# The FFN input pass of a graph and FFN kernel without the zero products behind TensorE's transposes

## What was changed

The constant, the zero tile, its PSUM bank, GpSimd's zeroing of it and both groups of four products go. Nothing else is touched.

```diff
-FILLERS = 4
...
-        filler, ps_f = T.sb("filler", [P, 512], BF16), T.ps("pf")
...
             def _(pool):
                 pool.memset(tiny[:, :], EPS * EPS)
-                pool.memset(filler[:, :], 0.0)
                 pool.memset(xr[:, :, :, :], 0.0).then_inc(cleared, 1)
...
-
-                def fill():
-
-                    for _ in range(FILLERS):
-                        pe.matmul(ps_f[:, :], filler[:, 0:P], filler[:, :], start=True, stop=True)
 
                 def send_back(q):
...
                         mm.then_inc(back, 1)
-                    fill()
 
                 def turn(q):
...
                         mm.then_inc(turned, 1)
-                    fill()
```

## The program it belongs to

```python
h = jax.nn.elu(_batch_norm(h, g2, beta2))          # end of the graph network
x = x + h
z = _layernorm(x, axis=-1)[None]                   # then a second layer norm in the FFN:
xn = (z - mu) * jax.lax.rsqrt(var + EPS) * gamma + beta
logits = jnp.einsum('bsd,de->bse', xn, Wr) + br    # 256 features to 8 experts
```

## The kernel as it stood

| | |
|---|---|
| time, median of 3 | 7819.01 us (7817.83 to 7819.31) |
| the profiled execution: its time / its span | 7814.09 us / 7812.3 us |
| mean granted TensorE clock over the span | 0.873 |
| TensorE matmuls busy, share of the span | 4617.4 us, 59% |
| VectorE busy | 4737.8 us, 61% |
| ScalarE busy | 1597.3 us, 20% |
| GpSimd busy | 4909.0 us, 63% |
| the filler products in the trace | 200, from 6616.6 to 6778.3 us |

### Its profile

How to read it: one execution, slowest core, us unless ns; L and a number is a source line. 1 busy time by engine, 2 the same in 40 slices (tenths; PEclk the granted TensorE clock), 3 DMA queues, 4 the chain that set the end, 5 groups by cost and what they waited for, 6 DMA issues and landing times. The chain is left out here.

```text
span 7812.3 us, 158820 instructions
## 1 busy us (share of the span) xinstructions
PE 4617.4 (59%) x24533; PEld 3706.4 (47%) x24534; DVE 4737.8 (61%) x12100; ACT 1597.3 (20%) x6879; POOL 4909.0 (63%) x5135
## 2 busy tenths in 40 slices
PE   4423444444444666666666656666666665799993
PEld 3323333333334444444444444444444443589993
DVE  8643222222223777777777777777777787764445
ACT  4400000000002111111111141111111112553331
POOL 0167777777774777777777727777777775025552
PEclk9999999999999787778777777877778787799997
DMA  6401111111113555555555535555555554412226
GB/s 228 158 23 44 29 31 29 29 29 29 29 29 89 132 140 139 138 139 139 139 137 138 135 104 140 139 138 139 139 139 138 137 140 119 132 64 70 70 70 225
DMA packets 523646, 830.85 MB, mean 106 GB/s; under 512 B 147580, under 2 KB 374015, under 8 KB 516149
## 3 DMA queue, kind: packets, MB, share of 16 engines
q0 software_dynamic: 219840, 518.83, 25.4%
q1 hardware_dynamic: 260958, 274.56, 11.7%
q10 hardware_dynamic: 42006, 30.02, 1.2%
HBM read 727.57 MB, written 84.14 MB: 104 GB/s over the span
## 5 line engine op out<-in xcount | busy, mean ns | idle before, releaser
L809 POOL DMA_INDIRECT gat_rows<-gat_table,gat_idx x3096 | 2939.0, 949 | 1003.6 <-issue 901.0
L935 PE MATMUL gat_ps_sum<-gat_msg,gat_hot 128*128 128x260 f32 x6336 | 2182.7, 504 | 1074.4 <-DVE feat L955 1070.7
L935 PEld LDWEIGHTS gat_ps_sum<-gat_msg,gat_hot 128*128 128x128 f32 x6336 | 1501.7, 249 | 1442.1 <-DVE gat_msg L991 1100.7
L809 POOL DMA_INDIRECT gcn_rows<-gcn_table,gcn_idx x1614 | 1561.5, 967 | 840.5 <-issue 519.7
L935 PE MATMUL gcn_ps_sum<-gcn_rows,gcn_hot 128*128 128x64 f32 x3328 | 810.5, 426 | 1245.5 <-issue 679.2
L935 PEld LDWEIGHTS gcn_ps_sum<-gcn_rows,gcn_hot 128*128 128x128 f32 x3328 | 740.6, 328 | 1326.0 <-issue 866.5
L955 DVE SCALAR_TENSOR_TENSOR feat<-gcn_ps_sum,in_first,feat 128x64 f32 x416 | 118.0, 284 | 1434.2 <-PE gcn_ps_sum L935 1431.0
L918 PEld LDWEIGHTS gat_ps_near<-gat_tab,gat_hot_t 128*128 128x128 bf16 x6336 | 260.9, 102 | 745.0 <-issue 503.6
L918 PE MATMUL gat_ps_near<-gat_tab,gat_hot_t 128*128 128x24 bf16 x6336 | 296.3, 178 | 431.9 <-DVE gat_hot L967 427.4
L967 DVE TENSOR_TENSOR gat_hot<-gat_count,mod_t 128x512 f32<-128x512 f32 x792 | 539.5, 681 | 1.2
L991 DVE TENSOR_TENSOR gat_msg<-gat_rows,gat_ps_as 128x1024 f32<-128x1024 f32 x396 | 479.0, 1210 | 49.0 <-issue 47.9
(11 more groups left out here) (378 smaller groups left out, 6513.4 us busy)
## 6 DMA issues: line engine op xcount, KB each, us to landing
gat_mod<-mod_now SPq DMA_DIRECT2D x792, 128.0 KB
gat_ahead<-gat_table SPq DMA_DIRECT2D x6144, 1.0 KB
gi_mods<-mod_rows SPq DMA_DIRECT2D x52, 1024.0 KB, 4.6
gcn_ahead<-gcn_table ACTq DMA_DIRECT2D x3200, 0.2 KB
gcn_ahead<-gcn_table SPq DMA_DIRECT2D x3200, 0.2 KB
gat_rows<-gat_table,gat_idx POOLq DMA_INDIRECT x3096
gat_ahead<-gat_table ACTq DMA_DIRECT2D x3072, 1.0 KB
gcn_rows<-gcn_table,gcn_idx POOLq DMA_INDIRECT x1614, 2.4
```

The lines of the kernel that those rows point to most:

```text
L809: pool.indirect_dma_start(B["rows"][:, j, k, :], None, table, bass.IndirectOffsetOnAxis(ap=B["idx"][:, j, k:k + 1], axis=0)).then_inc(rows ...
L935: mm = pe.matmul(B["ps_sum"][b][:, 0:width], B["hot"][:, j, k, :], rhs, start=(k == 0), stop=(k == CH - 1))
```

## Timing with the edit

New time over old: 1.0017, so close to no change.

The kernel became slower by a small, clear amount: 7832.37 us (median of 20, 7823.12 to 7838.65) against 7818.92 us (median of 20, 7815.10 to 7824.61), a ratio of 1.0017 with a 95% interval of 1.001 to 1.0023. That is 13.5 us.

What follows compares the result with a forecast made beforehand. The prediction took TensorE and VectorE as both full in the pass's steady middle, with VectorE limiting any gain, and a serial ring in the tail. Terms -1 + 2 - 7 - 0.5 = -6.5 us gave 7812.5 us, range 7803 to 7824.

Steps and rivals of the forecast that it cites:

- -1 us for the steady part: Steady middle of the pass: some 14 quads gain 0.1 us each without fillers, if the clock stays; VectorE limits the gain.
- +2 for clock dips: Steady part: new gaps of about 1.6 us a quad bring clock dips, costing 0 to 5 us, likeliest 2.
- -7 for the tail: Last six quads, a serial ring: fillers leave its path, saving about 9 us, or about 5 at low clock; 7 taken.
- -0.5 for the start: Ahead of ScalarE's start: GpSimd's zeroing of the filler adds about 0.5 us to the gain.
- but TensorE is then full, which brought the clock back within about 5 us before: Steady part: after a dip to half clock, full work on TensorE was expected to restore the clock within about 5 us.
- the cost of a quad at half clock: Steady part: a quad's TensorE work without fillers takes 6.94 us at half clock, 1.6 us over VectorE's pace.
- The rival named as strongest: Clock stays at half through 14 steady quads, +1.6 us each, less 5 in the tail: +17 us, 7836 us; chance 0.05.

## Review

### Why the prediction was wrong

**The main cause.** Without the filler products TensorE ran the steady part of the pass at half clock, 1.2 GHz, for 40 and then 48 us in which it was full of the pass's own work, 6.72 us a quad, where a quad before had taken 5.46 us, paced by VectorE (busy for 97% of that time). That made the front, the stretch from the pass's first transpose to VectorE's last join, 139.0 us long instead of 126.0, and that is 13.0 of the 13.5 us between the medians. Five runs show it: filler products behind either one of the two kinds of transposes gave 126.2 and 125.8 us; the same products cut from 512 to 8 columns gave 136.6; full ones in the opening quads alone gave 139.4; and with no filler but half of the score products left out, so that a quad at half clock took 5.20 us, the stretch was 126.1.

**The sum.** The prediction said -1 us for the steady part, +2 for clock dips, -7 for the tail, -0.5 for the start: 7812.5 us, a range of 7803 to 7824. Measured were 7832.37, outside the range and on the other side of before, though still within 0.2% of it, the class to which 0.90 was given.

**The step that failed: "but TensorE is then full, which brought the clock back within about 5 us before".** That the clock would dip was right, and so was the cost of a quad at half clock: 6.94 us were forecast, 6.72 measured. But a full TensorE wasn't enough to bring the clock back within 5 us. Without fillers the engine was busy for 40.00 of 40 us with transposes and scores and stayed at 0.50, and then for 48 us again; with fillers in the opening quads only, it stayed there for 68 us. The returns within 5 us that the prediction had read from the trace before all had filler products in them. They were taken for the effect of a full TensorE.

The fillers aren't the only way back, though. Without any, the clock was up at 6651.03 behind 3.5 us of transposes; with half of the scores left out it was back 3.3 us after a fall (6705.40 to 6708.70); and in the run with fillers in the opening only, the same groups of work brought it back after 68 us one time and after 3.3 us another. With fillers behind send_back it took 3.25 to 5.2 us. So the runs show that in the front the clock came back within about 5 us where long fillers ran, and sometimes only after 40 to 68 us without them. They don't show why.

The prediction had also read the dip itself from one stretch of five us (clock 0.66, 3.76 us of work). In the three stretches of five us ahead of it TensorE worked for 2.0 to 2.5 us only, and the clock was at 1.00 in each. This is the last of them:

```profile
6630.00:6635.00 5.00, 2.03 (x12) 1.20 (x12) 4.67 (x13) 4.04 (x7) 0.00 (x0) 1.00 0.37 114
```

**What the step cost.** For the steady stretch the prediction had -1 and +2 us, together +1; the front came to +13.0. From the ninth to the twenty-fifth send_back, 16 quads took 87.4 us before and 101.9 after. Twelve of them ran at half clock for 6.73 us each, against a mean of 5.46 before: +15.2. The other four gave back 0.7. The opening up to the ninth added 0.8 us, and VectorE's lag behind the last transposes shrank from 3.4 to 1.2 us: 15.2 - 0.7 + 0.8 - 2.2 = 13.1 us.

The Trainium skill, in "TensorE: Matmul & The Clock Gate", section "HAM oscillation — how this bites in real kernels", describes a kernel in which a DMA wait of 3 to 5 us between groups of products lets the clock fall, so that the next group starts cold. The trace agrees as to a fall at a wait, though a shorter one (1.79 us for VectorE, then transposes at half clock). It differs in what follows: no group waited again, and the clock stayed at half for the 48 us behind.

**The steady gain of 1 us** couldn't show, since TensorE took over as the bound. With one filler group of the two left the stretch was 125.8 and 126.2 us against 126.0: VectorE was nearly the bound already, as the prediction said, and the gain to be had is within the scatter.

**The tail: -7 us were forecast, +0.3 measured.** The tail is the stretch from VectorE's last join to the logits. In it the last six quads run as a ring: transposes, scores and ScalarE's copy each wait for the one before. The fillers did lie on that path. But the shorter ring ran at half clock throughout, 6.17 us a turn, where five turns before averaged 6.50 with a part at full clock: 1.6 us gained, not 7. The end behind the last turn gained another 1.7 us (7.65 instead of 9.33), and the scores ahead of the first, now at half clock, took 1.6 back (4.44 us from their start to the first turn instead of 2.87). And at the last join TensorE was 1.8 us short of starting these scores, where before it had started them 0.3 us ahead: 2.1 us of backlog from the slow front. Where the front was kept fast and only the fillers behind the last six turns, or behind all turns, were left out, the tail was 41.1 and 40.5 us against 44.4. So a tail gain of 3 to 4 us exists, and the term was twice too large even by itself.

**The start: -0.5 us** was right, for GpSimd no longer zeroes the filler tile. From GpSimd's first instruction of the pass to the first transpose it was 9.0 us before and 8.6 after.

**The rival named as strongest was what came.** "The clock stays at half through the steady part", 7836 us, was 4 us off the measured time; it had a chance of 0.05 and lay outside the range. Its mechanism is the one that came, but the closeness of its number is in part luck: it had 22 us of loss in the steady part, where 14.5 came over the 16 quads, and 5 us of gain in the tail, where none came. The rows before couldn't separate a clock that returns by any full work from one that returns by the fillers, as no stretch of the pass was without fillers. A range that covered both would have had to reach 7836.

What stays open is by which property the long filler products bring the clock back so soon. They differ from the pass's own work in type, in length and in what they load. The length matters: with 8 instead of 512 columns and all else kept, the front was 136.6 us and not 126.0. The type alone doesn't decide, for in the routing behind the pass float products of 204 columns held 1.00 for 50 us without a filler (6850 to 6900 us of the kernel before). Open too is why the same transposes and scores brought the clock back after 3.3 us in some places and not in 40 to 68 us in others.

### What to carry to other kernels

Work that looks useless on an engine must be judged by the state it keeps, not by the time it takes: price the real work at half clock (up to double its duration at full clock; here 3.47 us became 6.72) and compare it with the pace of the engine that sets the loop; only if that is larger do fillers earn their place, as here (6.72 us against 5.46), and not once a quarter of its products is gone (5.20 us). Evidence that the clock recovers has to come from a stretch that has no fillers in it, and from more than one return in it. And look for less of the same: one group a quad did here what two did, and leaving out those of the serial tail made it 3 to 4 us shorter.

### What the runs showed of the hardware

- TensorE at 0.50 for 40 us while it was busy for 40.00 of them, with 128x128 float transposes and 8-column score products. The Trainium skill, in "TensorE: Matmul & The Clock Gate", section "What's actually happening", says that the gate opens when the engine has recently been busy. By these rows, being busy in the profile was not enough; the measurement decides here.
- The length of a pause didn't decide whether the clock fell. It fell behind pauses of 0.80 (kernel before, at 6656.24), 1.79 and 1.94 us; it was still up behind pauses of 2.49, 1.61 and 1.85 us in the opening of the kernel before.
- The return took 3.25 to 5.2 us with a group of four 512-column bf16 products behind the pause. With the pass's own work alone it took 3.3 us in some places and 40 and 68 us in others.
- Four products of 8 columns in the same place, with the same weight loads, didn't keep the clock: 0.69 on average over 80 us, against 0.56 with none, 0.89 and 0.96 with one long group a quad and 1.00 with two.
- The time of the pass doesn't follow the mean clock: 0.65 with less work gave the same 126 us as 0.89, 0.96 and 1.00.
